# One core, RWKV attention with a routed expert layer: the reciprocal of the attention's denominator computed another way

**Profiler page.** How to read it: one execution, slowest core, us unless ns; L and a number is a source line. 1 busy time by engine, 2 the same in 40 slices (tenths; PEclk the granted TensorE clock), 3 DMA queues, 4 the chain that set the end, 5 groups by cost and what they waited for, 6 DMA issues and landing times.

```text
span 652.4 us, 9966 instructions
## 1 busy us (share of the span) xinstructions
PE 586.8 (90%) x3314; PEld 465.2 (71%) x3314; DVE 533.8 (82%) x848; ACT 349.8 (54%) x568; POOL 211.5 (32%) x159
## 2 busy tenths in 40 slices
PE   1647799999999999999999996999999999999991
PEld 0523465776766766867767754678999999999991
DVE  5789459799798798897997998975988888888860
ACT  3286635365445453553654433436677677777750
POOL 1436110321222203203212212022566656657443
PEclk9979799999999999999999999899999999999996
DMA  7552310010010100100100100528678878878612
GB/s 265 188 163 72 133 53 1 1 64 2 26 40 0 64 0 0 64 0 0 64 0 24 40 1 0 193 32 298 210 194 236 256 197 252 235 201 278 200 25 32
DMA packets 36133, 66.97 MB, mean 103 GB/s; under 512 B 7440, under 2 KB 30224, under 8 KB 31504
## 3 DMA queue, kind: packets, MB, share of 16 engines
q1 hardware_dynamic: 29568, 56.74, 25.4%
q0 software_dynamic: 6144, 8.65, 7.5%
q10 hardware_dynamic: 400, 1.31, 0.6%
HBM read 52.54 MB, written 13.11 MB: 101 GB/s over the span
## 4 chain that ended last, share of the span: by engine, by line
PE 61%; DVE 20%; issue 8%; ACT 4%; POOL 2%; DMA 2%; SPq 0%; DVEq 0%; ACTq 0%; POOLq 0%
PE pair L838 13%; PE pair L268 12%; PE pair L270 11%; PE pair L269 11%; DVE arena L1213 5%; DVE arena L1231 1%; DVE arena L1205 1%; PE pair L932 1%; DVE gates L1088 1%; DVE arena L1223 1%; PE pair L961 1%; PE pair L848 1%; PE pair L924 1%; PE pair L910 1%; PE pair L916 1%
## 5 line engine op out<-in xcount | busy, mean ns | idle before, releaser
L268 PE MATMUL pair<-rounded 128*128 128x256 f32 (+1 forms) x640 | 207.1, 324 | 0.2 <-DVE rounded L1439 0.2
L270 PE MATMUL pair<-rounded 128*128 128x256 f32 (+1 forms) x640 | 195.4, 305 | 0.0
L269 PE MATMUL pair<-rounded 128*128 128x256 f32 (+1 forms) x640 | 195.0, 305 | 0.0
L447 POOL TENSOR_TENSOR rounded<-arena,rounded 128x512 fp32r<-128x512 f32 (+1 forms) x44 | 71.6, 1638 | 271.9 <-DVE rounded L1258 167.7
L268 PEld LDWEIGHTS pair<-rounded 128*128 128x128 f32 x640 | 122.6, 192 | 8.5 <-issue 4.9
L269 PEld LDWEIGHTS pair<-rounded 128*128 128x128 f32 x640 | 122.7, 192 | 8.2 <-issue 4.5
L270 PEld LDWEIGHTS pair<-rounded 128*128 128x128 f32 x640 | 122.3, 191 | 5.6
L838 PE MATMUL pair<-h,rounded 128*128 128x512 f32 x256 | 118.9, 592 | 0.0
L732 ACT ACTIVATE arena<-pair,arena 128x256 f32<-128x256 f32 x128 | 53.7, 471 | 56.5 <-PE pair L270 56.5
L620 ACT ACTIVATE h<-pair 128x512 f32<-128x512 f32 x64 | 38.2, 597 | 80.6 <-PE pair L270 79.6
L838 PEld LDWEIGHTS pair<-h,rounded 128*128 128x128 f32 x256 | 47.8, 189 | 38.4 <-issue 34.6
(11 more groups left out here) (188 smaller groups left out, 965.6 us busy)
## 6 DMA issues: line engine op xcount, KB each, us to landing
zT<-in_fc SPq DMA_DIRECT2D x32, 1024.0 KB, 6.9
zT<-in_x SPq DMA_DIRECT2D x16, 256.0 KB, 4.7
token_rows<-arena SPq DMA_DIRECT2D x8, 512.0 KB, 3.0
arena<-in_x SPq DMA_DIRECT2D x8, 512.0 KB, 3.6
y<-arena SPq DMA_DIRECT2D x8, 512.0 KB, 2.9
arena<-in_fc_b SPq DMA_DIRECT2D x16, 128.0 KB, 4.0
arena<-in_w_proj SPq DMA_DIRECT2D x1, 1280.0 KB, 7.3
arena<-in_w_fk SPq DMA_DIRECT2D x1, 1024.0 KB, 6.8
```

What stands on the lines that cost most here:

```text
L268: nc.tensor.matmul(o, wh, xh, start=start, stop=False)
L269: nc.tensor.matmul(o, wh, xl, start=False, stop=False)
L270: return nc.tensor.matmul(o, wl, xh, start=False, stop=stop)
L447: G.tensor_tensor(lo, v, hi.bitcast(F32), ALU.subtract).then_inc(done, 1)
```

**Starting point.**

| quantity | value |
|---|---|
| median of 3 runs | 655.33 us (654.8 to 655.53) |
| the profiled execution: its time, its span | 654.22 us, 652.4 us |
| TensorE (PE) busy | 586.8 us, 90% |
| VectorE (DVE) busy | 533.8 us, 82% |
| ScalarE (ACT) busy | 349.8 us, 54% |
| the reciprocal, 8 times | 52.4 us, 6.55 us each |
| TensorE busy in 192.5 to 209.0 us, slices 3 to 7 of a pass | 16.48 of 16.50 us |
| a ScalarE pass over 128x1024 in SBUF (Exp, L606) | 1.06 us |
| a ScalarE table load, 2 in the kernel | 1.28 us |

**Computes.**

```python
ed = jnp.exp(-jnp.exp(time_decay))
eu = jnp.exp(time_first)
def step(carry, kv_t):
    a, b = carry
    kt, vt = kv_t
    y = (a + eu * kt * vt) / (b + eu * kt)
    return ((ed * a + kt * vt, ed * b + kt), y)
...
return jax.nn.sigmoid(r) * wkv @ Wo.T
```

**Change tried.** The iterated reciprocal of `den` goes. ScalarE makes a seed in `rcp`, which is the storage of `bp` (read for the last time when `den` is formed): the absolute reciprocal root of `den`, then its square. VectorE then does `den*rcp`, the numerator as before, and `(den*rcp - 2)*rcp`, which is the negative of a Newton step, and the sign goes into the last product. The root needs another function table than the exponential; `table_of_exp` runs a one-column Exp, which loads the exponential's table back. In the passes the seed comes after slice 2 and the table after slice 7; for sequence 0 both come after the logits of step b = 2 of the prologue. Four pieces that stood after slices 3 to 6 go to slices 1, 3, 4 and 5, and the last total of the search goes from slice 6 to slice 5.

```diff
-TOTALS = (1, 2, 4, 6)
+TOTALS = (1, 2, 4, 5)
+INPUTS = (1, 3, 4, 5)
...
+        rcp = bp[:, :, 1:T + 1]
...
+            def seed(b):
+                act.wait_ge(den_ready, b + 1)
+                A.activation(rcp, den, ACT.Abs_reciprocal_sqrt).then_inc(square_ready, 1)
+                act.wait_ge(square_ready, b + 1)
+                A.activation(rcp, rcp, ACT.Square).then_inc(recip_ready, 1)
+
+            def table_of_exp():
+                A.activation(warm[:, 1:2], prm[:, FIRST, 0:1], ACT.Exp)
...
                 channels(b)
                 logits(b - 2)
+                if b == 2:
+                    seed(0)
+                    table_of_exp()
...
                 def between(f):
-                    if more and 3 <= f < 3 + 2 * CC:
-                        if f == 3:
+                    if f == 2:
+                        seed(b)
+                    if more and f in INPUTS:
+                        if f == INPUTS[0]:
                             act.wait_ge(xm2_ready, CC * b)
-                        mix_in(b + 1, 1 - k, f - 3)
+                        mix_in(b + 1, 1 - k, INPUTS.index(f))
+                    if f == HF - 1:
+                        table_of_exp()
...
-                ch.step(V.reciprocal(den, den))
+                dve.wait_ge(den_ready, b + 1)
+                dve.wait_ge(recip_ready, b + 1)
+                ch.step(V.tensor_tensor(den, den, rcp, ALU.mult))
                 dve.wait_ge(th_ready, b + 1)
                 ch.step(V.scalar_tensor_tensor(num, th, 1.0, num, ALU.add, ALU.mult))
+                ch.join(behind=1)
+                ch.step(V.scalar_tensor_tensor(den, den, 2.0, rcp, ALU.subtract, ALU.mult))
...
-                ch.link(V.scalar_tensor_tensor(kv, num, 0.5, den, ALU.mult, ALU.mult))
+                ch.link(V.scalar_tensor_tensor(kv, num, -0.5, den, ALU.mult, ALU.mult))
```

More of the change, by code:

```diff
@@ L38 @@
 MAG_BITS = 31
-TOTALS = (1, 2, 4, 6)
+TOTALS = (1, 2, 4, 5)
+INPUTS = (1, 3, 4, 5)
 STEPS = 5
-DVE_PASS = 29
+DVE_PASS = 28
 (LN1_G, LN1_B, LN2_G, LN2_B, TM1, CM1, TM2, CM2, DECAY, FIRST, NORM_W) = range(11)
@@ L206, in build @@
         gate = take(2 * HALVES).rearrange("p (k h) -> p k h", k=2)
-        warm = sb("warm", [P, 1])
+        warm = sb("warm", [P, 2])
         idx_g = sb("idx_g", [P, 2, HALVES], U32)
@@ L218, in build @@
         proj_high, proj_low, fk_high, fk_low = (sem(n) for n in ("proj_high", "proj_low", "fk_high", "fk_low"))
-        den_ready = sem("den_ready")
+        den_ready, recip_ready, square_ready, scales_used = (sem(n) for n in ("den_ready", "recip_ready", "square_ready", "scales_used"))
         params_in, bits_in, weights_mixed = sem("params_in"), sem("bits_in"), sem("weights_mixed")
@@ L468, in _ @@
                 power2(g)
-            pool.wait_ge(den_ready, 1)
+            pool.wait_ge(scales_used, 1)
             for i in range(4):
@@ L775, in _ @@
             rows_high(0, 0)
-            A.activation(warm[:, :], prm[:, NORM_W, 0:1], ACT.Gelu)
+            A.activation(warm[:, 1:2], prm[:, NORM_W, 0:1], ACT.Gelu)
             act.wait_ge(b1_in, 16)
@@ L1230, in wkv @@
                 for c in range(CC):
-                    ins = ch.step(V.scalar_tensor_tensor(den[:, c, :], ek[:, c, :], first[:, c:c + 1], bp[:, c, 0:T], ALU.mult, ALU.add))
+                    ins = V.scalar_tensor_tensor(den[:, c, :], ek[:, c, :], first[:, c:c + 1], bp[:, c, 0:T], ALU.mult, ALU.add)
+                ins.then_inc(den_ready, 1)
                 if search:
@@ L1246, in wkv @@
                     scales(2)
-                    V.memset(warm[:, :], 0.0).then_inc(den_ready, 1)
-                ch.step(V.reciprocal(den, den))
+                    V.memset(warm[:, 0:1], 0.0).then_inc(scales_used, 1)
+                dve.wait_ge(den_ready, b + 1)
+                dve.wait_ge(recip_ready, b + 1)
+                ch.step(V.tensor_tensor(den, den, rcp, ALU.mult))
                 dve.wait_ge(th_ready, b + 1)
                 ch.step(V.scalar_tensor_tensor(num, th, 1.0, num, ALU.add, ALU.mult))
+                ch.join(behind=1)
+                ch.step(V.scalar_tensor_tensor(den, den, 2.0, rcp, ALU.subtract, ALU.mult))
                 if tail:
```

**After the run.** New time over old: 0.9959, so close to no change.

The changed kernel takes 652.67 us (median of 6 runs, 652.24 to 653.19), against 655.08 us before beside it (6 runs, 654.42 to 655.53). The ratio is 0.9959, with a 95% interval of 0.9946 to 0.9972: 1.8 to 3.5 us less. The profiled execution took 652.37 us, with a span of 650.6 us against 652.4 before.

The account below looks back on a forecast made before the run. The prediction took TensorE to set the time in the passes and the reciprocal to lie on the prologue's chain of waits. Last pass 1.4, prologue 0.8, loop passes nothing: 2.2 us less, about 653.2; it predicted 653.3 us, range 650.8 to 656.0.

Parts of the forecast that it names:

- one wait of TensorE in the last pass: Last pass: TensorE waits 1.41 us for a VectorE chain containing the reciprocal; 4.1 us less on VectorE ends it, minus 1.4 us.
- The six loop passes: Slices 3 to 7 of six passes: TensorE sets the time, VectorE's saving only lengthens its wait at the statistics; gain nothing.
- the 4.1 forecast: Loop passes: VectorE loses a 6.55 us reciprocal, gains two passes of 1.22 us each, and comes through some 4.1 us earlier.
- The risk that was named: Late seed: TensorE waits about 0.5 us at slice 5 in six passes, prologue lag costs 2 us; 658.9 us, slower 0.15.
- the step that failed: Prologue: VectorE gains about 2 us, ScalarE lags 3.4 us, delaying the first output projection; gain 0.8 us, between minus 2 and plus 2.
- The price of 1.22 us: VectorE: each of the two added elementwise passes was estimated at the 1.22 us of a like one.
- The sum of 2.2 us: Whole kernel: 1.4 us from the last pass plus 0.8 us from the prologue, 2.2 us less, about 653.2 us.

**Why the sum was right and one of its terms was not.**

**The main cause: one wait of TensorE in the last pass.** The prediction gave 1.4 us to a wait of TensorE for VectorE after slice 6 of the last pass, where VectorE's selection chain follows the reciprocal. That was right. The wait was 1.41 us; after the change TensorE's sum of the counts starts there 1.55 us earlier, at 384.01 instead of 385.56 us, with no wait, while at the sum before it the two kernels are still level (374.24 and 374.26 us). With the division changed in the last pass alone the kernel is 1.7 us faster (ratio 0.9975, 0.9963 to 0.9986). With it changed everywhere else the wait is back and no gain can be told from zero (0.999, 0.9975 to 1.0004); that interval alone would allow 1.6 us, but in its trace only 0.18 us had been gained ahead of the wait. The whole change gives 2.4 us (0.9959, 0.9946 to 0.9972), its profiled execution 1.8 us in the span. By the traces 1.55 of those 1.8 us are this wait; whether the 2.4 us of the medians hold a little more from elsewhere, the intervals leave open.

**The six loop passes: nothing, as forecast.** Each lost a reciprocal of 6.55 us and gained two passes of 1.22; the last product of the division started 3.1 us earlier, not the 4.1 forecast, as VectorE began its new passes 0.2 us later and then waited 0.68 us for a sum of counts. But TensorE is busy for 16.45 of 16.50 us over slices 3 to 7, and VectorE's next step needs TensorE's output: its wait there grew from 2.34 to 5.50 us and the step began at 212.78 instead of 212.75 us. The risk that was named, a seed that comes too late and a count that is late for the total at slice 5, did not come about: VectorE began its first new pass at 195.32 us, 0.1 us after its last own work, and TensorE's only waits for counts in these passes are those after slice 2 that it had before (4.2 us in six passes before, 4.4 after).

**The prologue: the step that failed.** The prediction had VectorE win 2 us there, ScalarE fall 3.4 us behind, and 0.8 us of gain left over. The lag came, 3.3 us, but VectorE's 2 us did not: its three passes took 1.75, 2.28 and 2.29 us, since GpSimd was subtracting beside them, and its cast started 0.55 us later than before. The price of 1.22 us had been read from a pass in which GpSimd was idle at that moment. Nor would the 2 us have been a gain: with GpSimd's work moved away the three passes took 1.22 or 1.23 us each, yet the kernel became no faster, because the output projection that follows stands on TensorE behind transposes that ScalarE's lag had delayed: it started at 63.85 us against 63.67.

The lag itself cost TensorE more than its length, which the prediction did not count. After a wait for ScalarE of 4.30 instead of 0.98 us, TensorE's next transposes and logits took 2.4 us longer, at a mean granted clock of 0.52 where it had been 1.00, and the projection started 4.6 us later than before (63.67 instead of 59.10 us). What paid most of this back is that TensorE no longer waits for VectorE behind the projection, 3.14 us before. With 3.0 us more of table loads on ScalarE the kernel took about 3 us longer. So ScalarE's lag, with the slower TensorE behind it, holds the prologue after the change; that VectorE held it before is read from the waits of the trace and was not tested. The term is about 0, not 0.8 us: ScalarE's second norm came 0.97 us late (74.84 instead of 73.87 us), and the two kernels reach the first count of the search for the routing thresholds at 91.29 us both.

The sum of 2.2 us came near the measured 2.4 us although it counted 0.8 us that was not there; the measured interval of 1.8 to 3.5 us is too wide to make that a merit. Taken from 655.33 us before, the sum gives 653.1 us and not the 653.2 and 653.3 that were written, a difference far below what these runs can tell.

**What to carry to other kernels.**

A division that costs 52 us of busy time on an engine that is 82% busy was worth about 2 us here, since only one of its eight places ended a wait of the engine that sets the time: look for the wait that ends last at each place, not for the busy share. Work moved to another engine has to be priced at its worst place too; here, in the prologue, the helper had no slack, and table loads that were free in the loop set the pace, and the wait that ScalarE's lag put into TensorE was followed by 2.4 us of slower matmuls. And the price of an instruction should be read where its neighbours run as they will beside it.

**What the runs showed of the hardware.**

A switch of ScalarE's function table cost its load and no more: the load took 1.28 us, and in the prologue the next activation began 1.29 us after the load did (47.62 to 48.91 us); with two more loads put behind these, each was followed 1.29 to 1.30 us after its start. The Trainium skill, page "ScalarE: Activation LUTs", section "What ACT_TABLE_LOAD costs", gives about 1283 ns for the load, which this trace confirms, and about 1380 ns for a drain with every switch, of which it shows nothing.

VectorE's three elementwise passes with two inputs in SBUF took 1.75, 2.28 and 2.29 us beside GpSimd's subtractions and 1.22 or 1.23 us with these moved away, and GpSimd's four went from 4.94 to 6.91 us; the reciprocal, with one input, took 6.55 us beside the same four subtractions as in a loop pass. So the replacement is dearer next to GpSimd than its duration alone says, and the reciprocal is not. The Trainium skill, page "SBUF — State Buffer", section "Who interferes with whom", says that a VectorE instruction with two SBUF inputs contends with a GpSimd instruction that reads SBUF, and one with at most one input, outside its two-port modes, does not; the trace agrees on both.

TensorE's granted clock was low after long waits of that engine, and not equally low after each. In the changed kernel TensorE waited 4.30 us for ScalarE in the prologue, and over the next 5.2 us its mean granted clock was 0.52, mostly the lower of its two levels (0.5 is 1.2 GHz, 1.0 is 2.4); eight transposes took 1.94 us and four logit matmuls 3.43. In the three other kernels with the seed in the prologue the wait was 4.29 us or more and the eight transposes took 1.94 us as well; with the reciprocal kept there the wait was 0.98 us and the same instructions took 1.07 and 1.89. After a wait of 3.65 us, at 76 to 82 us, the mean was 0.54 in the kernel before and 0.72 in the changed one, and eight transposes took 1.97 and 1.21 us; why the two differ is not shown. In the prologue a lag of 3.3 us on another engine thus cost TensorE 2.4 us more.
